# Four graph layers on eight cores: inputs packed into one array, the first pair multiplied as float32, 20 warm-up products, small steps in PSUM, another order

### What is the reference?

```python
# layer 0 (layer 2: the same with score bias a_i + c_j, and no Wo or layer norm)
q, k, v = x @ Wq.T + bq, x @ Wk.T + bk, x @ Wv.T + bv        # split into 8 heads of 32
logits = einsum('bhqd,bhkd->bhqk', q, k) / sqrt(32) + log(clip(adj, 1e-8))
x = layer_norm(x + (softmax(logits) @ v) @ Wo.T + bo)
# layer 1 and layer 3
f = x @ fc + fc_b
masked = (f @ wq + qb) + (f @ wk + kb).T + (1 - adj) * -1e9
masked = where(masked >= 0, masked, 0.01 * masked)
x = softmax(masked) @ f + x
```

### What was edited?

All inputs are packed on the host into one array with one row of values for each partition, and eight long transfers bring it in where there were eighteen and one more on ScalarE's queue. The first pair's queries, keys and values are plain float32 products of the raw inputs, without high and low parts. TensorE runs 20 products on the zeroed tile where it ran 8. The negated row maximum is written into PSUM, where the gate of layer 2 is subtracted and added in one instruction for each graph (there were two, through a tile in SBUF), and the gate's constant is added by ScalarE while it evicts the values. The negated mean of the layer norm moves from VectorE to GpSimd. Some waits that others imply are gone, and the lists of all engines and the PSUM banks of many steps are in a new order (only the start of TensorE's, ScalarE's and VectorE's is shown). The leaky step stays one VectorE instruction as it was.

```diff
+DIRECT = 1
...
+XW, WW = KT * PN, KT * D
+PARTS = [("x0", XW), ("q0", WW), ("small", C_ALL), ("k0", WW), ("v0", WW),
+         ("adj_t0", 2 * N), ("x1", XW), ("o0", WW), ("adj_t1", 6 * N), ("x2", XW), ("x3", XW),
+         ("x_rows", G * D), ("fc_rev", 2 * WW), ("fc1", WW),
+         ("q2", WW), ("k2", WW), ("v2", WW), ("fc3", WW), ("adj", G * N)]
+FIRSTS = ["x0", "k0", "adj_t0", "adj_t1", "x_rows", "fc_rev", "q2", "adj"]
...
-        XT = sb("XT", [P, PAIRS, KT, PN])
+        raw = sb("raw", [P, C_RAW])
         XH = sb("XH", [P, PAIRS, KT, PN], FP32R)
...
-        negmax = sb("negmax", [P, R4, 2, KT])
-        nm_soul = sb("nm_soul", [P, 2, R4, 2, KT])
...
+        def direct_columns(pe, n, o, slot):
+
+            wait_loaded(pe, f"x{n}")
+            wait_loaded(pe, W_SLOTS[slot])
+            for m in range(KT):
+                for k in range(KT):
+                    mm = nc.tensor.matmul(o[:, m * PN:(m + 1) * PN], w_raw[slot][:, k, m * P:(m + 1) * P], XT[n][:, k, :],
+                                          start=(m == k == 0), stop=(m == k == KT - 1))
+            return mm
+
+        def pe_queries_direct(pe, n, b):
+            direct_columns(pe, n, B[:, b, :], WQ[0]).then_inc(q_ready, 1)
+
+        def pe_keys_direct(pe, n, b):
+            direct_columns(pe, n, B[:, b, :], WK[0]).then_inc(k_ready, 1)
+
+        def pe_values_direct(pe, n, b):
+            slot = WV[0]
+            wait_loaded(pe, f"x{n}")
+            wait_loaded(pe, W_SLOTS[slot])
+            for j in BOTH:
+                for k in range(KT):
+                    mm = nc.tensor.matmul(B[:, b, j * D:(j + 1) * D], XT[n][:, k, j * N:(j + 1) * N], w_raw[slot][:, k, :],
+                                          start=(j == k == 0), stop=(j == k == KT - 1))
+            mm.then_inc(v_ready, 1)
...
         def pe_scores(pe, n):
 
-            pe.wait_ge(q_done, n + 1)
-            pe.wait_ge(k_done, n + 1)
-            wait(pe, exp_done, 4 * n)
             gated = layer_of(n) == 1
...
-            pe_warm(pe, 8)
-            pe_queries_high(pe, 0, 0)
-            pe_queries_low(pe, 0, 0)
-            pe_keys_high(pe, 0, 1)
-            pe_keys_low(pe, 0, 1)
-            pe_values(pe, 0, 2)
+            pe_warm(pe, 20)
+            pe_queries_direct(pe, 0, 0)
+            pe_keys_direct(pe, 0, 1)
+            pe_values_direct(pe, 0, 2)
             pe_scores(pe, 0)
             pe.wait_ge(q_done, 1)
             pe_queries(pe, 1, 0)
             pe.wait_ge(k_done, 1)
-            pe_keys(pe, 1, 1)
+            pe_rows(pe, 1)
             pe_transpose_max(pe, 0)
-            pe.wait_ge(v_done, 1)
-            pe_rows(pe, 2)
             pe_scores_t(pe, 0)
             pe.wait_ge(q_done, 2)
+            pe_keys(pe, 1, 0)
+            pe.wait_ge(rows_done, 1)
+            pe_gates(pe, 1)
+            pe_scores(pe, 1)
+            pe.wait_ge(v_done, 1)
+            pe_sums(pe, 0, 0, 2)
+            pe.wait_ge(k_done, 2)
             pe_queries(pe, 2, 0)
-            pe.wait_ge(k_done, 2)
-            pe_keys(pe, 2, 1)
-            pe_scores(pe, 1)
-            pe.wait_ge(q_done, 3)
-            pe_values(pe, 1, 0)
-            pe.wait_ge(rows_done, 1)
-            pe_sums(pe, 0, 0, 2)
             pe_sums(pe, 0, 1, 3)
             pe_attend(pe, 0, 0, 2)
             pe_transpose_max(pe, 1)
             pe_attend(pe, 0, 1, 3)
             pe_scores_t(pe, 1)
+            pe.wait_ge(q_done, 3)
+            pe_keys(pe, 2, 0)
+            pe.wait_ge(gate_w_lo, 2)
+            pe.wait_ge(gate_const_done, 2)
+            pe_values(pe, 1, 1)
+            pe_scores(pe, 2)
...
+                wait(act, nms_done, 2 * (pair_of(n) - 1))
+                nc.scalar.activation(soul[:, n % 2, :], B[:, b:b + 2, D], ACT.Identity, bias=small[:, C_G:C_ALL])\
+                    .then_inc(soul_done, 1)
+                nc.scalar.copy(node[:, n % 2, :], B[:, b:b + 2, D + 1])
...
-            act.dma_start(small[:, :], smalls).then_inc(load_small, 16)
             nc.scalar.preload_act_table_set("natural_log_exp_and_others")
-            act_high_x0(act, 0)
             act_high_w(act, 0)
-            act_high_w(act, 1)
+            act_high_w(act, 2)
             act_scaled_bias(act)
-            act_high_w(act, 2)
             act_queries(act, 0, 0)
             act_high_x0(act, 1)
             act_high_x0(act, 2)
+            act_high_w(act, 1)
+            act_high_x0(act, 3)
             act_values(act, 0, 2)
             act_max_t(act, 0)
+            act_queries(act, 1, 0)
             act_high_w(act, 3)
...
         def dve_max(dve, n):
             dve.wait_ge(s_ready, n + 1)
-            nc.vector.tensor_reduce(negmax[:, :, :, :].rearrange("p r j m -> p r (j m)"),
+            nc.vector.tensor_reduce(SC[:, 0, 0:R4 * JM].rearrange("p (r c) -> p r c", c=JM),
                                     SC[:, :, :].rearrange("p r (c n) -> p r c n", c=JM), AX.X, ALU.max, negate=True)\
                 .then_inc(max_done, 1)
 
         def dve_split_max(dve, n):
             dve.wait_ge(max_done, n + 1)
             wait(dve, mt_ready, n)
-            nm = negmax[:, :, :, :].rearrange("p r j m -> p (r j m)")
+            flat = SC[:, 0, 0:R4 * JM]
             if layer_of(n) == 1:
                 dve.wait_ge(soul_done, pair_of(n) + 1)
-                for i, op in enumerate((ALU.subtract, ALU.add)):
-                    src = nm_soul[:, 0] if i else negmax
-                    for j in BOTH:
-                        ins = nc.vector.tensor_scalar(nm_soul[:, i, :, j, :], src[:, :, j, :], soul[:, n % 2, j:j + 1], None, op)
-                    ins.then_inc(nms_done, 1)
-                    dve.wait_ge(nms_done, 2 * pair_of(n) + i + 1)
-                nm = nm_soul[:, 1].rearrange("p r j m -> p (r j m)")
-            nm = nm.unsqueeze(1).broadcast_to([P, R4, R4 * JM])
+                nm = flat.rearrange("p (r j m) -> p r j m", j=2, m=KT)
+                for j in BOTH:
+                    a = soul[:, n % 2, j:j + 1]
+                    nc.vector.tensor_scalar(nm[:, :, j, :], nm[:, :, j, :], a, a, ALU.subtract, ALU.add).then_inc(nms_done, 1)
+                dve.wait_ge(nms_done, 2 * pair_of(n) + 2)
+            nm = flat.unsqueeze(1).broadcast_to([P, R4, R4 * JM])
...
-            dve_low_x0(dve, 0)
+            dve_low_w(dve, 0)
+            dve_keys(dve, 0, 1)
             dve_selector(dve)
-            dve_low_w(dve, 0)
-            dve_low_w(dve, 1)
-            dve_low_w(dve, 2)
-            dve_keys(dve, 0, 1)
             dve_low_x0(dve, 1)
             dve_max(dve, 0)
             dve_split_max(dve, 0)
-            dve_keys(dve, 1, 1)
-            dve_rows(dve, 2)
+            dve_low_w(dve, 1)
+            dve_rows(dve, 1)
+            dve_keys(dve, 1, 0)
             dve_max(dve, 1)
...
+            wait(pool, nmean_done, n)
+            nc.gpsimd.tensor_scalar(neg_mean[:, :, :], mv[:, :, 0:1], -1.0, None, ALU.mult).then_inc(neg_done, 1)
             pool.wait_ge(ve_done, n + 1)
             wait(pool, z_done, 2 * n)
             nc.gpsimd.tensor_tensor(rstd[:, :, :], veps[:, :, :], mhalf[:, :, :], ALU.pow).then_inc(rstd_done, 1)
+            pool.wait_ge(neg_done, n + 1)
+            pool.wait_ge(rstd_done, n + 1)
+            nc.gpsimd.tensor_tensor(nmean[:, :, :], neg_mean[:, :, :], rstd[:, :, :], ALU.mult).then_inc(nmean_done, 1)
...
-            sp.dma_start(XT[:, 0], xt[:, 0]).then_inc(load_xt[0], 16)
-            sp.dma_start(w_raw[:, 0], weights[:, 0]).then_inc(load_w[0], 16)
-            sp.dma_start(w_raw[:, 1], weights[:, 1]).then_inc(load_w[1], 16)
-            sp.dma_start(w_raw[:, 2], weights[:, 2]).then_inc(load_w[2], 16)
-            sp.dma_start(ADJT[:, 0:2, :], adjt[:, 0:2]).then_inc(load_adjt[0], 16)
-            sp.dma_start(XT[:, 1], xt[:, 1]).then_inc(load_xt[1], 16)
-            sp.dma_start(w_raw[:, 3], weights[:, 3]).then_inc(load_w[3], 16)
-            sp.dma_start(ADJT[:, 2:, :], adjt[:, 2:]).then_inc(load_adjt[1], 16)
-            sp.dma_start(XT[:, 2], xt[:, 2]).then_inc(load_xt[2], 16)
-            sp.dma_start(XT[:, 3], xt[:, 3]).then_inc(load_xt[3], 16)
-            sp.dma_start(fc_raw[:, :, :, :], fc_rev).then_inc(load_fc, 16)
-            sp.dma_start(X[:, :, :], x).then_inc(load_x, 16)
-            sp.dma_start(ADJ[:, :, :], adj).then_inc(load_adj, 16)
-            sp.dma_start(w_raw[:, 4], weights[:, 4]).then_inc(load_w[4], 16)
-            sp.dma_start(w_raw[:, 5], weights[:, 5]).then_inc(load_w[5], 16)
-            sp.dma_start(w_raw[:, 6], weights[:, 6]).then_inc(load_w[6], 16)
-            sp.dma_start(w_raw[:, 7], weights[:, 7]).then_inc(load_w[7], 16)
-            sp.dma_start(w_raw[:, 8], weights[:, 8]).then_inc(load_w[8], 16)
+            for i, end in enumerate(LOAD_ENDS):
+                part = slice(column_of(FIRSTS[i]), end)
+                sp.dma_start(raw[:, part], raw_in[:, part]).then_inc(load[i], 16)
```

(143 more changed lines are left out.)

532 lines of the change are left out of this document (245 added, 287 removed).

### What does the profiler show before the change?

The page is one execution under the profiler, slowest core; times in us unless marked ns, Lnnn a source line. Parts: engine busy times, 40 slices in busy tenths (PEclk is TensorE's granted clock), DMA queues, the critical chain, the costliest instruction groups (busy, mean ns, idle before and its releaser), DMA issues. The chain is left out here.

```text
span 154.3 us, 4353 instructions; the slowest of 8 cores (149.8 to 154.3 us)
## 1 busy us (share of the span) xinstructions
PE 132.0 (86%) x1692; PEld 110.7 (72%) x1692; DVE 101.6 (66%) x201; ACT 85.9 (56%) x197; POOL 85.8 (56%) x90
## 2 busy tenths in 40 slices
PE   6239999979999898589988996999998986988781
PEld 2039999849878875489956996779977974965550
DVE  0043661475997359844959967777595699597982
ACT  3054335339608945765586576448725835566740
POOL 1002303997993699779992379602990692295100
PEclk9965999999699999968999999999999999599999
DMA  4999971000000000000000000000000000001013
GB/s 70 159 336 397 327 258 44 4 0 4 0 0 6 2 6 0 0 0 4 0 4 0 4 0 0 4 0 2 6 4 0 0 4 0 4 10 58 4 68 136
DMA packets 3859, 7.44 MB, mean 48 GB/s; under 512 B 384, under 2 KB 1664, under 8 KB 3712
## 3 DMA queue, kind: packets, MB, share of 16 engines
q1 hardware_dynamic: 3696, 7.08, 15.0%
q10 hardware_dynamic: 144, 0.09, 0.3%
HBM read 6.12 MB, written 1.05 MB: 46 GB/s over the span
## 5 line engine op out<-in xcount | busy, mean ns | idle before, releaser
L1331 POOL TENSOR_TENSOR E<-E,edge 128x512 f32<-128x512 f32 x32 | 40.5, 1289 | 22.6 <-ACT E L739 22.3
L1012 DVE TENSOR_REDUCE negmax<-SC 128x16 f32<-128x2048 f32 x8 | 18.3, 2286 | 8.0 <-PE SC L308 8.0
L205 PE MATMUL B<-w_hi,XH 128*128 128x258 f32 (+1 forms) x64 | 19.3, 302 | 1.2 <-POOL XL L1322 0.8
L206 PE MATMUL B<-w_lo,XH 128*128 128x258 f32 (+1 forms) x64 | 18.2, 285 | 0.0
L207 PE MATMUL B<-w_hi,XL 128*128 128x258 f32 (+1 forms) x64 | 18.2, 284 | 0.0
L221 PE MATMUL B<-XH,w_hi 128*128 128x256 f32 x64 | 12.1, 315 | 5.3 <-ACT w_hi L682 5.3
L205 PEld LDWEIGHTS B<-w_hi,XH 128*128 128x128 f32 x64 | 12.3, 192 | 3.2 <-issue 1.4
L221 PEld LDWEIGHTS B<-XH,w_hi 128*128 128x128 f32 x64 | 9.5, 207 | 6.6 <-ACT XH L690 6.2
L1293 POOL TENSOR_SCALAR edge<-ADJT 128x256 f32<-128x256 f32 x8 | 6.9, 862 | 11.3 <-DMA ADJT<-in_adjt 10.8
L345 PE MATMUL B<-E,ones 128*32 128x256 f32 x128 | 10.6, 405 | 2.0 <-issue 0.7
L206 PEld LDWEIGHTS B<-w_lo,XH 128*128 128x128 f32 x64 | 12.3, 192 | 0.0
(11 more groups left out here) (121 smaller groups left out, 329.1 us busy)
## 6 DMA issues: line engine op xcount, KB each, us to landing
w_raw<-in_weights SPq DMA_DIRECT2D x9, 256.0 KB, 13.5
XT<-in_xt SPq DMA_DIRECT2D x4, 256.0 KB, 8.9
X<-in_x SPq DMA_DIRECT2D x1, 1024.0 KB, 12.4
out<-X SPq DMA_DIRECT2D x3, 256.0 KB, 2.2
fc_raw<-in_fc_rev SPq DMA_DIRECT2D x1, 512.0 KB, 9.9
ADJ<-in_adj SPq DMA_DIRECT2D x1, 512.0 KB, 13.6
ADJT<-in_adjt SPq DMA_DIRECT2D x1, 384.0 KB, 8.1
out<-X SPq DMA_DIRECT2D x2, 128.0 KB, 1.9
```

The costliest lines, as they stand in the source:

```text
L205: nc.tensor.matmul(o, l_hi, r_hi, start=start, stop=False)
L206: nc.tensor.matmul(o, l_hi, r_lo, start=False, stop=False)
L1012: nc.vector.tensor_reduce(negmax[:, :, :, :].rearrange("p r j m -> p r (j m)"), SC[:, :, :].rearrange("p r (c n) -> p r c n", c=JM), AX.X, ...
L1331: nc.gpsimd.tensor_tensor(e, e, edge[:, f, g, :].unsqueeze(1).broadcast_to([P, 2 * KT, N]), ALU.mult)\
```

### How fast was the old version?

| what | value |
|---|---|
| time, median of 3 runs | 154.94 us (154.85 to 156.98) |
| the profiled execution: its own time, and the span of its slowest core | 156.05 us, 154.3 us |
| spans of cores 0 to 7 | 152.0, 151.1, 149.8, 154.3, 151.3, 151.9, 151.7, 152.6 us |
| mean granted TensorE clock of cores 0 to 7 | 0.954, 0.966, 0.977, 0.945, 0.989, 1.000, 0.966, 0.965 |
| busy share of the span: TensorE, VectorE, ScalarE, GpSimd | 86%, 66%, 56%, 56% |
| HBM read, and mean rate over the span | 6.12 MB, 46 GB/s |

### What happened to the run time?

Run time went up by 1.7%.

| | before | changed |
|---|---|---|
| time, median | 155.72 us (154.72 to 157.06) | 158.59 us (157.95 to 158.74) |
| ratio to before | | 1.0166, 95% interval 1.0115 to 1.0217: slower, but not clearly by 2% |
| first scores start, slowest core (3 before, 1 changed) | 17.00 us | 12.29 us |
| granted TensorE clock, mean by core | 0.945 to 1.000 | 0.800 to 0.822 |
| busy: TensorE, VectorE | 132.0, 101.6 us | 146.1, 87.7 us |

What follows compares the result with a forecast made beforehand. TensorE was taken to bound the middle, a chain across engines the start and end. For the slowest core, 154.9 - 1.5 - 0.5 - 1.6 = 151.3 us, between 147.5 and 155 us.

Steps and rivals of the forecast that it cites:

- Twenty warm-up products at the pace of the first eight would end near 9.9 us: Start of TensorE: eight warm-up products take 3.60 us, so twenty at that pace end near 9.9 us, when queries begin.
- The first transfers land about then: Start of the kernel: the first input transfers have about landed near 9.9 us, when the warm-up products end.
- Twelve direct products last 5.6 us: Start of TensorE: uncast float32 products of 256 columns take 0.465 us each, so the twelve last 5.6 us.
- Scores 1.5 us earlier on the slowest core: Start on core 3: scores begin near 15.5 us, before at 17.00 us; some 1.5 us should reach the slowest core.
- Twenty warm-up products give a full clock, and nothing but a late transfer could lower it: Start of TensorE: full clock expected from 9.9 us, where core 3 had 0.60 between 10 and 17 us.
- My counter-case: Late first transfer, clock falling during direct products, new order meeting a fall in TensorE's middle: 158.5 us; over 2% slower: 0.07.
- The row maximum of layer 2 gives 0.5 us, at most 1.8 us: Layer 2: one instruction of about 0.23 us less per graph, 0.45 us for each of four pairs; 0.5 us counted.
- What leaves VectorE gives nothing: Negated mean and the gate's constant leave VectorE, which is 66% busy: counted as nothing.
- The sum of the gains, 3.6 us: Whole kernel: 1.5 us from the start, 0.5 us from the row maximum, 1.6 us from casts and order.
- casts and order: Fewer casts at the start and the lists' new order may close waits in middle and end: 1.6 us, softest term.

### Why was the prediction wrong?

**The main cause.** The prediction was 151.3 us, faster; the kernel took 158.59 us against 155.72 us, ratio 1.0166. The main cause is a fall of the granted TensorE clock to 0.81 at 11.0 to 13.5 us, on nearly every pair of cores (22 of 24), after which it never reads 1.00 again. In the two executions in which one pair kept its clock, the cores that fell had spans of 154.4 to 156.9 us and those that did not 141.0 to 145.1 us. TensorE's busy time shows it: 146.1 us where it was 132.0 us, for as many instructions (1692). The fall costs 11 to 12 us (158.59 less 147.19 or 146.40, two variants without a fall, named below) and buries a gain of some 9 to 10 us.

What went before the fall: the change starts all cores sooner and removes every pause from TensorE's first real products, so that a dense stretch of 5.3 to 5.6 us, begun at full clock, runs beside the input transfers. With 8 warm-up products in place of 20 the kernel took 147.19 us, with the first pair cast and split again 146.40 us, with two pauses of 0.93 and 0.78 us between the first pair's products 148.95 us, none of the three with a fall, in 16 pairs each; with 108 warm-up products, so that the same stretch came after the last transfer, 2 of 20 pairs fell. Neither the 20 warm-up products nor the uncast products are needed for a fall: with 8 warm-up products and the second pair uncast too, 6 of 24 pairs fell, in the profile before the second pair began, and with the first pair split and nineteen short transfers 8 of 16 did.

The Trainium skill, page "TensorE: Matmul & The Clock Gate", Part 1, describes a peak-current limiter that takes the clock to 13/16, 0.8125, once three cores of a die run dense matmuls, and that zero operands don't trip. The traces agree on the level (0.81) and, in the one execution of it, on the operands: on zeros the same instructions took 147.29 us with clocks of 0.96 to 1.00. They differ on the group: here cores fell in pairs, as cores 0 and 1 at 0.81 while cores 2 and 3 of the same die ran at 1.00 and 0.99 (first pair split, short transfers).

**Step by step.**

- *Twenty warm-up products at the pace of the first eight would end near 9.9 us.* Wrong: the first eight run at the lower level, and on the slowest core (1) the last twelve at the full one. The weight loads of those twelve follow each other every 0.21 us (2.47 us in all), the first ones every 0.43 us, and over the cores the direct products start at 6.8 to 8.1 us.
- *The first transfers land about then.* Wrong, on core 1 the first lands about 4.0 us after it is issued, where the first of the kernel before took about 7.7 us (core 3); ScalarE's first cast begins at 4.74 us, before at 8.49 us.
- *Twelve direct products last 5.6 us.* Right: 5.3 to 5.6 us.
- *Scores 1.5 us earlier on the slowest core.* Too small: core 3 has them at 12.61 us, before at 17.00 us, 4.4 us earlier.
- *Twenty warm-up products give a full clock, and nothing but a late transfer could lower it.* This is the step that failed. The clock is full until 11 us, then 0.81; what I took for the cure of the half clock was followed, with the dense products behind it, by another fall, which the sum had at nothing. My counter-case named 158.5 us and a clock that falls while the direct products run, but from a late first transfer, and no transfer was late: the products follow the warm-up without a gap. That its number came near was luck.
- *The row maximum of layer 2 gives 0.5 us, at most 1.8 us.* The steps on the gate took VectorE 3.0 us (16 instructions) and take 1.9 us (8), so the most was 1.1 us: the fused step takes 0.29 us each where the step that it replaces took 0.23 us. What of it reached the end wasn't measured. The term left out what the negated maximum in PSUM gives: the four casts that read it from SBUF in layer 0 took up to 1.21 us, that one beside a GpSimd instruction, and all eight from PSUM took 0.21 to 0.23 us, three of them beside GpSimd instructions, as this one:

```profile
L1031 DVE CAST nm_split<-negmax x4: 195/284/1214, 20.6 to 60.7; 128x64 fp32r<-128x64 f32 x4
...
29.66 0.22 DVE L1080 CAST nm_split<-SC 128x64 fp32r<-128x64 f32 x1
```

- *What leaves VectorE gives nothing.* Too small for VectorE's own time. I priced a step by its operand. In the kernel before, the negated mean, 2 values a partition, took 0.15 us when GpSimd was idle and 1.23 us beside GpSimd's product of 128x512 values:

```profile
48.50 0.15 DVE L1082 SCALAR_TENSOR_TENSOR nmean<-mv,rstd 128x2 f32<-128x2 f32 x1
...
92.68 2.51 POOL L1331 TENSOR_TENSOR E<-E,edge 128x512 f32<-128x512 f32 x2
92.75 1.23 DVE L1082 SCALAR_TENSOR_TENSOR nmean<-mv,rstd 128x2 f32<-128x2 f32 x1 [1.09 <-POOL rstd L1345]
```

  The four of these cost VectorE 3.8 us, the four steps on the gate's constant another 3.8 us, and ScalarE waited 4.9 us for the former. In the changed kernel both are gone from VectorE, and VectorE is busy 87.7 us where it was 101.6 us. How much of that reached the end wasn't measured by itself.
- *The sum of the gains, 3.6 us (1.5 for the start, 0.5 for the row maximum, 1.6 for casts and order).* Without the fall it was 9 to 10 us (ratios 0.936 and 0.939), so the direction forecast for the work was right and its size less than half. The shares of the terms weren't measured by themselves.

**What stays open.** Why the clock doesn't come back: from 60 to 100 us TensorE is as busy in kernels that never fell (38.2 of 40 us) as in the changed one (38.6 of 40 us), and the first stay at 1.00. What the chip itself adds: the runs were on three chips and the changed kernel was not repeated beside them. On the chip of the run with two pauses no run showed a fall. The runs with 8 warm-up products and with the first pair split shared another chip, where the kernel before with 20 warm-up products did fall, in 3 of 40 pairs. That pauses decide rests on three kernels: the one with two pauses; the one with the first pair split and short transfers, where in the profile both pairs without a pause fell and both with a pause on one core did not; and the one with the first pair split and long transfers, where one core of every pair was held up and none fell. One pair is not explained: with 8 warm-up products and the second pair uncast, cores 0 and 1 fell though core 0 had a gap of 1.57 us before its first real product. It is a chance, not a switch.

### What carries over to other kernels?

After any change that fills TensorE on all cores, read the granted clock of every core before any other row: a ratio near 1 hid a gain of 6% and a loss of 8%. Where dense float32 work on eight cores begins while the inputs are still landing, a pause under a microsecond between groups of products can be worth more than the time that it takes (148.95 us with two of them, 158.59 us without, in runs that may have been on different chips). Price small VectorE steps by what GpSimd does beside them, and where their values come from PSUM anyway, leave them there (the cast of the row maximum: up to 1.21 us from SBUF, at most 0.23 us from PSUM).

### What did the runs show of the hardware that I had not expected?

- A third level of the granted clock, 0.81, taken by pairs of cores: 22 of 24 pairs in the changed kernel, 8 of 16 with short transfers and no uncast product, 6 of 24 with 8 warm-up products and two uncast pairs, 3 of 40 in the kernel before with 20 warm-up products, 2 of 20 when the same dense stretch came after the transfers, none of 16 with two pauses. The kernel before never showed it (no core's mean clock under 0.938).
- In the changed kernel it falls about 4 to 6 us after the first real product, and the clock reads 0.81 or 0.50 for the other 140 us, though the stretch of real products before it lasted 4 to 6 us.
- A kernel in which one pair of four falls takes as long as one in which all do: 159.18 us at the median with 6 of 24 pairs, 158.59 us with 22 of 24.
- The granted clock reads 1.00 in the first 4 us, while eight warm-up products of 512 columns take 3.60 us, 0.43 us each, the pace of 1.2 GHz; later ones take 0.21 us. There the pace of the products tells the clock, not the column.
